# First attention of a four-stage kernel: q and k as two fp32r parts in 32 rows per head instead of three bf16 parts in 96

**Profile.** How to read it: one execution, slowest core, us unless ns; L and a number is a source line. 1 busy time by engine, 2 the same in 40 slices (tenths; PEclk the granted TensorE clock), 3 DMA queues, 4 the chain that set the end, 5 groups by cost and what they waited for, 6 DMA issues and landing times.

```text
span 587.0 us, 9325 instructions
## 1 busy us (share of the span) xinstructions
PE 551.1 (94%) x3700; PEld 431.8 (74%) x3700; DVE 311.6 (53%) x476; ACT 206.3 (35%) x335; POOL 335.1 (57%) x327
## 2 busy tenths in 40 slices
PE   8889989999999999999999997999995899999996
PEld 5645444678888888888888885888884678888884
DVE  0877757472455454221004678888996355444066
ACT  0467757232222222220000105777887243333000
POOL 2395501005988757657589685456565249977611
PEclk9979999999999999999999998999998989999999
DMA  8311100003553541221113222322230003222212
GB/s 261 126 36 38 55 19 2 0 2 94 174 179 126 166 157 54 55 55 54 53 56 106 57 90 68 96 55 58 55 87 27 0 19 108 90 73 71 55 54 90
DMA packets 24989, 44.29 MB, mean 75 GB/s; under 512 B 2673, under 2 KB 6129, under 8 KB 24945
## 3 DMA queue, kind: packets, MB, share of 16 engines
q1 hardware_dynamic: 20288, 34.54, 20.3%
q10 hardware_dynamic: 4656, 9.14, 4.6%
HBM read 37.38 MB, written 2.10 MB: 67 GB/s over the span
## 4 chain that ended last, share of the span: by engine, by line
PE 62%; issue 16%; POOL 12%; DVE 6%; ACT 3%; DMA 1%; POOLq 0%; DVEq 0%
PE banks L512 19%; PE banks L514 18%; PE banks L516 13%; DVE smax L1165 3%; PE banks L607 2%; PE banks L622 2%; POOL z L382 2%; POOL rstd L364 2%; POOL ring L501 2%; POOL vs L389 2%; PE banks L528 2%; POOL cT L380 2%; PE banks L572 2%; POOL ring L497 1%; DMA xT<-xT 1%
## 5 line engine op out<-in xcount | busy, mean ns | idle before, releaser
L512 PE MATMUL banks<-xh,ring 128*128 128x512 f32 x400 | 158.8, 397 | 5.7 <-issue 3.3
L514 PE MATMUL banks<-xl,ring 128*128 128x512 f32 x400 | 158.0, 395 | 2.6 <-issue 2.6
L501 POOL TENSOR_TENSOR ring<-raw,ring 128x512 fp32r<-128x512 f32 x75 | 100.3, 1338 | 5.9
L512 PEld LDWEIGHTS banks<-xh,ring 128*128 128x128 f32 x400 | 76.2, 191 | 23.1 <-issue 6.9
L514 PEld LDWEIGHTS banks<-xl,ring 128*128 128x128 f32 x400 | 76.3, 191 | 18.8 <-issue 3.1
L516 PE MATMUL banks<-xh,ring 128*128 128x512 f32 x224 | 87.2, 389 | 0.0
L497 POOL TENSOR_TENSOR ring<-raw,uscale 128x512 fp32r<-128x512 f32 x42 | 45.0, 1072 | 70.3 <-PE banks L516 53.1
L512 PE MATMUL banks<-ring,hid 128*128 128x512 f32 x184 | 71.8, 390 | 0.0
L516 PE MATMUL banks<-ring,hid 128*128 128x512 f32 x184 | 71.6, 389 | 0.0
L987 ACT CAST hid<-hf 128x512 fp32r<-128x512 f32 x46 | 28.5, 620 | 113.4 <-DVE hf L1259 76.5
L364 POOL TENSOR_TENSOR rstd<-mv,half 128x1 f32<-128x1 f32 x32 | 19.3, 604 | 81.0 <-DVE mv L1235 80.1
(11 more groups left out here) (132 smaller groups left out, 910.5 us busy)
## 6 DMA issues: line engine op xcount, KB each, us to landing
raw<-units SPq DMA_DIRECT2D x87, 256.0 KB, 2.6
scan<-units ACTq DMA_DIRECT2D x8, 1024.0 KB, 5.9
kbd<-kT SPq DMA_DIRECT2D x32, 128.0 KB, 2.4
x_tok<-x SPq DMA_DIRECT2D x1, 2048.0 KB, 9.7
out<-x_tok SPq DMA_DIRECT2D x8, 256.0 KB, 2.0
xT<-xT SPq DMA_DIRECT2D x4, 256.0 KB, 6.7
xT<-xT SPq DMA_DIRECT2D x2, 512.0 KB, 8.0
bias<-b SPq DMA_DIRECT2D x1, 768.0 KB, 4.1
```

The costliest lines, as they stand in the source:

```text
L501: nc.gpsimd.tensor_tensor(lo, w, hi.bitcast(F32), ALU.subtract).then_inc(w_ready, 1)
L512: nc.tensor.matmul(psum, sh, mh, start=first, stop=False)
L514: mm = nc.tensor.matmul(psum, sh, ml, start=False, stop=last and sl is None)
```

**Starting point.**

| what | value |
|---|---|
| time, median of three | 586.16 us (584.47 to 586.87) |
| profiled execution, its own time | 588.82 us |
| its span in the trace | 587.0 us |
| TensorE matmuls busy | 551.1 us, 94% |
| VectorE busy | 311.6 us, 53% |
| ScalarE busy | 206.3 us, 35% |
| GpSimd busy | 335.1 us, 57% |
| mean granted TensorE clock | 0.982 |

**Computes.**

```python
    def _L0_attn_ref(x, Wqk_w, Wqk_b, Wv_w, Wv_b, Wo_w, Wo_b):
        B, N, D = (8, 128, 512)
        H = 8
        HEAD_DIM = D // H
        E = HEAD_DIM // H
        b, n, _ = x.shape
        qk = (x @ Wqk_w.T + Wqk_b).reshape(b, n, H, E, 2)
        q = jnp.transpose(qk[..., 0], (0, 2, 1, 3))
        k = jnp.transpose(qk[..., 1], (0, 2, 1, 3))
        v = (x @ Wv_w.T + Wv_b).reshape(b, n, H, E)
        v = jnp.transpose(v, (0, 2, 1, 3))
        scores = jnp.einsum('bhqd,bhkd->bhqk', q, k)
        attn = jax.nn.softmax(scores, axis=-1) / jnp.asarray(HEAD_DIM ** 0.5, x.dtype)
        out = jnp.einsum('bhsl,bhlv->bhsv', attn, v)
        out = jnp.transpose(out, (0, 2, 1, 3)).reshape(b, n, H * E)
        return out @ Wo_w.T + Wo_b
...
    x = L0_attn_x
    x = _layernorm(x + _L0_attn_ref(x, ...), axis=-1)
    x = _layernorm(x + _L0_ffn_ref(x, ...), axis=-1)
    x = _layernorm(x + _L1_attn_ref(x, ...), axis=-1)
    x = _layernorm(x + _L1_ffn_ref(x, ...), axis=-1)
```

**Change tried.** q and k are split into two fp32r parts, a high and a low one, and three pairings (24 rows) with two rows for the maxima fill 32 rows per head. Four heads' stacks make one 128 x 128 block, which one transpose turns; so a stack of four heads takes four transposes of fp32 data and one evacuation of 128 x 512, and each score matmul reads 32 of 128 partitions. The two maxima products of a step are issued between the four transposed score products, and maxima go through the heads first and the tiles after. The bias of the projection is added on TensorE by a product with a row of ones; ScalarE, not VectorE, evacuates the second batch's projections; each batch has its own key stack. Outside the first attention, the first gate and up products use two pairs of banks in turn, the order of the tiles in the first down product changes, and in the second attention some operations of three engines change places.

```diff
-STACKS_ON_VECTOR = (1, 9, 11, 13, 15)
-STACK_STEP = {(0, 1): 8, (0, 3): 9, (1, 0): 10, (1, 2): 11, (2, 1): 12, (2, 3): 13, (3, 0): 14, (3, 2): 15}
+STACKS_ON_VECTOR = (1,)
+STACK_STEP = {(0, 1): 4, (0, 3): 5, (1, 1): 6, (1, 3): 7}
 GROUPS = 4
-TAIL = 1232
+TAIL = 1488
 EPS = 1e-5
-PARTS = 3
-ROWS = PARTS * PARTS * E0
-STACK = 96
+ROWS = 3 * E0
+STACK = 32
...
+        QT, KT, Qst, Kst, V0 = [], [], [], [], []
+        for b in range(B):
+            QT.append(sb(f"QT{b}", [P, 2, N], F32R, s0))
+            KT.append(sb(f"KT{b}", [P, 2, N], F32R, s0))
+            Qst.append(sb(f"Qst{b}", [P, TB, H0, STACK], F32R, s0))
+            Kst.append(sb(f"Kst{b}", [P, TB, H0, STACK], F32R, s0))
+            V0.append(sb(f"V0{b}", [P, TB, H0, 32], F32, s0))
...
-            return (2, 3) if layer == 0 or k % 2 else (0, 1)
-
-        def bank16(i):
-            return bank[i].bitcast(BF16)
+            return (2, 3) if k % 2 else (0, 1)
...
+            for i, rows in ((1, Kst[1]), (0, Qst[1])):
+                hi, lo = (stack(rows)[:, :, 0:2, :], stack(rows)[:, :, 2, :]) if i else \
+                    (stack(rows)[:, :, 0:3:2, :], stack(rows)[:, :, 1, :])
+                step(nc.gpsimd.tensor_copy(hi, twice(heads(1, i))))
+                nc.gpsimd.tensor_tensor(lo, heads(1, i), stack(rows)[:, :, 0, :].bitcast(F32), ALU.subtract)\
+                    .then_inc(pool_stack, 1)
...
                 for c in range(KC):
-                    mm = nc.tensor.matmul(bank[bank0(t)][:, 0:192], xT0[:, c, t * P:(t + 1) * P], w_qkv[:, c, :],
-                                          start=(c == 0), stop=(c == KC - 1))
-                mm.then_inc(pe_qkv0, 1)
-
+                    nc.tensor.matmul(bank[bank0(t)][:, 0:192], xT0[:, c, t * P:(t + 1) * P], w_qkv[:, c, :],
+                                     start=(c == 0), stop=False)
+                nc.tensor.matmul(bank[bank0(t)][:, 0:192], ones_row[:], b_qkv[:], start=False, stop=True)\
+                    .then_inc(pe_qkv0, 1)
+
+
+            def transpose_heads(to, rows, g):
+                for t in range(TB):
+                    mm = nc.tensor.transpose(bank[to][:, t * P:(t + 1) * P],
+                                             rows[:, t, 4 * g:4 * g + 4, :].rearrange("p h e -> p (h e)").bitcast(F32), ident[:])
+                return mm
...
-                src = (Kst, Qst[b])[i % 2]
-                for hh in range(2):
-                    for t in range(TB):
-                        c = hh * N + t * P
-                        mm = nc.tensor.transpose(bank16(stack_bank(n))[0:STACK, c:c + P],
-                                                 src[:, t, 2 * (i // 2) + hh, :], ident16[:])
-                mm.then_inc(pe_T, 1)
+                transpose_heads(stack_bank(n), (Kst, Qst)[i % 2][b], i // 2).then_inc(pe_T, 1)
...
-                    h, t = divmod(n % 32, TB)
-                    if m % (2 * TB) == 0:
-                        pe.wait_ge(*stack_read(8 * b + h))
-                        pe.wait_ge(*stack_read(8 * b + h + 1))
+                    t, r = divmod(m, 4)
+                    if m == 0:
+                        pe.wait_ge(*stack_read(2 * group))
+                        pe.wait_ge(*stack_read(2 * group + 1))
                     if n >= 2:
                         pe.wait_ge(dve_max, n - 1)
-                    nc.tensor.matmul(bank[n % 2], QT[b][0:STACK, h, t * P:(t + 1) * P], KT[b][0:STACK, h, :],
+                    rows = slice(32 * r, 32 * r + 32)
+                    nc.tensor.matmul(bank[n % 2], QT[b][rows, g, t * P:(t + 1) * P], KT[b][rows, g, :],
                                      start=True, stop=True).then_inc(pe_S, 1)
 
 
-            def transpose_max(group, i):
+            def transpose_max(group):
                 b, g = divmod(group, 2)
-                if i == 0:
-                    pe.wait_ge(dve_mparts, group + 1)
-                    if group == 0:
-                        pe.wait_ge(*stack_read(5))
-                    elif group == 3:
-                        pe.wait_ge(act_oT, 1)
-                    else:
-                        pe.wait_ge(*stack_read(4 * group + 7))
-                else:
-                    pe.wait_ge(act_W, 2 * group + 1)
-                for hh in range(2):
-                    for t in range(TB):
-                        c = hh * N + t * P
-                        mm = nc.tensor.transpose(bank16(7)[64:STACK, c:c + P],
-                                                 Qst[b][:, t, 4 * g + 2 * i + hh, 64:STACK], ident16[:])
-                mm.then_inc(pe_W, 1)
-
-
-            def scores_transposed(u, i):
+                pe.wait_ge(dve_mparts, group + 1)
+                pe.wait_ge(*((act_qkv1, 4), stack_read(7), (act_W, 2), (act_oT, 1))[group])
+                transpose_heads(7, Qst[b], g).then_inc(pe_W, 1)
+
+
+            def scores_transposed(u, i, products=()):
                 b, g, half = u // 4, u // 2 % 2, u % 2
                 n = 4 * u + i
                 if n == 0:
-                    for k in range(2, 8):
-                        pe.wait_ge(*stack_read(k))
-                if i % 2 == 0 and half == 0:
-                    pe.wait_ge(act_W, u + i // 2 + 1)
+                    pe.wait_ge(*stack_read(2))
+                    pe.wait_ge(*stack_read(3))
+                if i == 0 and half == 0:
+                    pe.wait_ge(act_W, u // 2 + 1)
                 if n >= 2:
                     pe.wait_ge(act_exp, n - 1)
+                rows = slice(32 * i, 32 * i + 32)
                 for kt in range(TB):
                     mm = nc.tensor.matmul(
                         banks[1 + n % 2][:, kt // 2, (kt % 2) * 256:(kt % 2) * 256 + 256],
-                        KT[b][0:STACK, 4 * g + i, kt * P:(kt + 1) * P],
-                        QT[b][0:STACK, 4 * g + i, half * 256:(half + 1) * 256], start=True, stop=True)
-                mm.then_inc(pe_ST, 1)
+                        KT[b][rows, g, kt * P:(kt + 1) * P],
+                        QT[b][rows, g, half * 256:(half + 1) * 256], start=True, stop=True)
+                    if kt == TB - 1:
+                        mm.then_inc(pe_ST, 1)
+                    if kt % 2 == 1 and products:
+                        scores_for_max(u // 2 + 1, products[kt // 2:kt // 2 + 1])
...
-                    if layer == 0 and k >= 1:
-                        pe.wait_ge(free, kk)
-                    if layer == 1 and k >= 2:
+                    if k >= 2:
                         pe.wait_ge(free, kk - 1)
...
-                order = ([6, 7, 0, 1, 4, 5, 2, 3], [4, 5, 6, 7, 0, 1, 2, 3])[layer]
+                order = [4, 5, 6, 7, 0, 1, 2, 3]
...
-            for _ in range(10):
+            for _ in range(12):
...
-                if m % 2 == 1 and m < 14:
-                    transpose_stack(2 + m // 2 - 1)
+                if m in (3, 5):
+                    transpose_stack((m + 1) // 2)
...
-                transpose_max(group, 0)
+                transpose_max(group)
                 if group:
                     weigh_values(2 * group - 1, 0)
                     weigh_values(2 * group - 1, 1)
                 for i in range(8):
                     u = 2 * group + i // 4
-                    scores_transposed(u, i % 4)
-                    if i == 0:
-                        transpose_max(group, 1)
-                    if group < GROUPS - 1:
-                        scores_for_max(group + 1, next_maxima(i))
+                    scores_transposed(u, i % 4, next_maxima(i) if group < GROUPS - 1 else ())
...
+                project1(s, 0)
                 if s >= 3:
                     transpose_x(2, s - 3, 3)
-                project1(s, 0)
...
+                nc.scalar.copy(stack(Qst[0])[:, :, 0:3:2, :], twice(heads(0, 0))).then_inc(act_stack, 1)
+
+            def evacuate_qkv1(t):
+                act.wait_ge(pe_qkv0, t + 1)
+                nc.scalar.copy(qkv[:, 1, :, t - TB, :], bank[bank0(t)][:, 0:192].rearrange("p (i x) -> p i x", i=3))\
+                    .then_inc(act_qkv1, 1)
...
+                nc.scalar.copy((KT, QT)[i % 2][b][:, i // 2, :], bank[stack_bank(n)]).then_inc(act_T, 1)
+
+            def evacuate_max(group):
                 b, g = divmod(group, 2)
-                h = 4 * g + 2 * i
-                act.wait_ge(pe_W, 2 * group + i + 1)
-                nc.scalar.copy(QT[b][64:STACK, h:h + 2, :],
-                               bank16(7)[64:STACK, :].rearrange("p (h n) -> p h n", h=2)).then_inc(act_W, 1)
+                act.wait_ge(pe_W, group + 1)
+                nc.scalar.copy(QT[b][:, g, :], bank[7]).then_inc(act_W, 1)
...
-                    v_blocks(s - 1, (0, 1))
+                    v_blocks(s - 1, (0, 1, 2))
+                    exp1(s - 1)
                 if s >= 3:
                     x_hi(2 * TILES + s - 3, 3)
                 if s >= 1:
-                    v_blocks(s - 1, (2,))
-                    exp1(s - 1)
                     v_blocks(s - 1, (3,))
...
+                k, q = stack(Kst[0]), stack(Qst[0])
```

(195 more changed lines are left out.)

**Estimate beforehand.** The prediction took TensorE to set the old group's pace and VectorE's maxima to hold the shorter one; 8 us from three groups plus allowances of 2, 0.5, 1.5 and 1.5 us made 13.5 us saved, so 572.5 us, range 561 to 584.

**After the run.** Slower: a run takes 2.9% more time than it did.

The changed kernel takes 602.9 us (median of four, 601.44 to 606.28) beside 586.5 us before: a ratio of 1.029, with a 95% interval of 1.023 to 1.035. The profiled execution took 606.28 us with a span of 604.3 us, 17.3 us more than before.

A forecast was written before the change was run, and what follows sets the result against it.

The forecast's parts named there:

- a clock of about one: Groups of the first attention: the 13.4 us a group was summed from profiled durations, with no lower clock priced in.
- a group with maxima at 13.4 us: First attention, eight steps between evacuations of the maxima's rows: 13.4 us instead of 16.2, between 12.4 at best and about 15.
- The other side: First attention's groups: TensorE idles between maxima, clock falls to about 0.6, a group takes 20 us, near 592 us; slower 0.08.
- 8 us from the three groups with maxima: First attention: 2.8 us saved in each of three groups by fewer transposes and evacuations, 8 us together.
- 2 us ahead of them: Ahead of the first attention's groups: an allowance of 2 us, as two parts are split instead of three.
- The smaller allowances: Not sums of rows: 0.5 us last group, 1.5 us first gate and up products, 1.5 us second attention.
- the second pair of banks of the first gate and up products: First gate and up products: an allowance of 1.5 us saved by getting a second pair of banks.
- the reordered second attention: Second attention: an allowance of 1.5 us saved, plus or minus 2, for its new order.
- The last group, counted as 0.5 us shorter: Last group of the first attention, which has no maxima: an allowance of 0.5 us saved.

**Why the prediction was wrong.**

**The main cause.** The score products read 32 of 128 rows instead of 96, and with them TensorE's granted clock stayed at half through most of the first attention: 0.63 on average from 24 us to the first gate product, where it had been 0.96. The kernel before drops to half as well, near 34 us, but is back at the full clock by 41 us; the changed kernel drops near 25 us, comes back only near 60 us, and drops again near 67 us. TensorE was already the engine that set the pace there (busy 9.7 of 10 us), so the four groups of four heads grew from 17.3, 16.2, 17.7 and 19.7 us to 22.5, 18.6, 23.5 and 25.7 us, and the first gate product behind them came 19.6 us later. Two edits show it from both sides. The kernel before with nothing changed but the score products, cut from 96 rows to 32 (which leaves out two thirds of the pairings and the subtraction of the maxima), went from 587.8 to 613.6 us, and the clock in that stage from 0.96 to 0.69. The changed kernel with nothing changed but the score products' rows, all 128 instead of 32 (each score is then the sum over four heads, with a constant to match), went from 602.9 to 579.9 us, and the clock from 0.63 to 0.96.

**The step that failed: a clock of about one.** The prediction priced a group with maxima at 13.4 us, held by VectorE, by adding up durations seen at the full clock: VectorE's 16 maxima, with a TensorE that had become shorter than they are. It counted instructions and loads; nothing in the sum depended on how many of the array's rows a product fills, so the cost of the lower clock stood at nothing. The measured groups with maxima took 18.6 to 23.5 us at a clock of 0.63 over the stage, and VectorE, which was to be the bound, waited 31.9 us for the maxima's products instead of 15.1 us.

**The other side was seen, but with the wrong mechanism and at 8%.** The prediction named a falling clock as the strongest way to a slower kernel, by idle gaps where transposes had been, with 592 us. Its sizes came close, a clock of 0.6 and 20 us a group, but by another way than it named. Gaps are not what kept the clock down: with dummy products of 128 rows in the first gaps it held at 1.00 to about 44 us, and then lay at 0.50 for 62 us in which TensorE was busy 60.0 us; the kernel took 603.6 us. In the changed kernel itself TensorE was busy for 12 us on end, from 44 to 56 us, at 0.50. What first makes the clock fall stays open: it falls in this stage in every one of these kernels, with 128 rows near 32 us, and gaps may have a part in that.

The Trainium skill, page "TensorE: Matmul & The Clock Gate", in Part 1 on the clock gate, says that the gate follows how busy the array has been lately and that idleness brings the half rate. Read with the busy share of the profile, this case's trace does not agree: the clock was 0.50 while TensorE was busy 12.0 of 12 us with 32-row score products, and 1.00 while it was busy 9.7 of 10 us with 96 rows, or 8.9 to 10.0 of 10 us with 128.

**The gain without the loss of clock.** The prediction expected 8 us from the three groups with maxima and 2 us ahead of them. With 128-row products, and the clock back at the full level as before, the three groups saved 2.7 us together. In that kernel products of different heads do not run side by side, as those in different strips of 32 rows can, so it does not show what 32 rows would save at a full clock. No run has a whole group of that kind. The nearest is a piece of the changed kernel's second group with the clock at 1.00: the first four steps and the score products of the fifth took 6.72 us (59.62 to 66.34 us), against 7.24 us with 128 rows (51.17 to 58.41 us). I estimate from these and from the 14.7 us of that group with 128 rows that it would take some 13.8 us, 0.52 us less for somewhat over half of its steps; so the 13.4 us of the prediction may have been near at a full clock. Ahead of the groups nothing was saved in the changed kernel: the maxima's rows are first transposed at 34.2 us, 34.05 us before. The first stack transposition starts at 17.70 instead of 19.56 us, but the bias products on TensorE, two instructions and 0.52 us from start to start for each of eight tiles, hold it for 4.2 us that it did not spend before, and the clock falls near 25 us; the two were not separated. With 128-row products and the clock at 1.00 beyond 30 us the same point stood at 32.95 us, 1.1 us earlier than before.

**The smaller allowances.** Between the first gate product and the second attention's first product 2.4 us were won (237.3 instead of 239.7 us, and 237.4 us in the kernel with 128 rows), where 1.5 us had been allowed for the second pair of banks of the first gate and up products; the new order of the first down product lies in the same stretch and was not separated. From the first to the last load for the projections of the reordered second attention it took 95.5 us before and after, where 1.5 us had been allowed. That does not show that the order is worth nothing: the clock there was 0.98 before and 0.96 after, and in the kernel with 128 rows, whose second attention is the same as in the changed kernel, it took 92.8 us at 1.00. The last group, counted as 0.5 us shorter, was 5.9 us longer, at the lower clock.

**What to carry to other kernels.**

When a change packs a contraction into fewer rows, price TensorE at the lower clock as well as at the full one, and compare: here 32 rows cost 23 us against 128 rows with the same number of instructions. A busy TensorE in the profile is no proof of a full clock, so read the granted clock of each stage beside the busy time; a stage where TensorE sets the pace can lose more to the clock than the removed instructions were worth. If rows are to be saved for space or evacuation, ask first whether the products themselves can stay tall. That was not built here: the kernel with 128 rows adds up the scores of four heads.

**What the runs showed of the hardware.**

Score products of 32 rows kept the clock low with bf16 data (0.69 on average from 24 us to the first gate product in the kernel before, cut to 32 rows) as with fp32r data (0.63), and with products of 128 rows in fp32r it was 1.00 from 40 to 100 us. They do not always keep it low: in the changed kernel it was 1.00 from 112 to 124 us, where 32-row products of the last group stand among transpositions and weighted values. What raises it again stays open. The rise near 60 us in the changed kernel came behind 2.9 us of transpositions and weighted values, which read all 128 rows; the same instructions at 58.84 us in the kernel with filled gaps did not raise it, nor did 4.8 us without score products from 97.0 us in the changed kernel.

Products of zeros, 128 rows by 512 columns in bf16, put between the 32-row products of the first stretch held the clock at 1.00 from 24 to 40 us, so values other than zero were not needed for that.

Products of different 32-row strips did run side by side. The order of time on TensorE in the changed kernel, just after that rise:

```profile
59.62 0.39 PE L573 MATMUL banks<-QT,KT 32*128 32x256 f32 x1
59.63 0.51 PE L550 MATMUL banks<-KT,QT 32*128 32x512 f32 x2
```

A transposed product of one head and a maxima product of another start 0.01 us apart. The Trainium skill, page "TensorE: Matmul & The Clock Gate", in "Why this matters for your kernels", advises such slices of 32 partitions because they run concurrently; the start times agree. In this kernel the clock outweighed it: side by side, and mostly at half the clock, it took 602.9 us, and with 128 rows one after another, mostly at the full clock, 579.9 us.
